# Cross-attention block on one core: value matmuls grouped by three chunks, the maximum as a 97th row, one copy of the mask

**Profiler page.** The page is one execution under the profiler, slowest core; times in us unless marked ns, Lnnn a source line. Parts: engine busy times, 40 slices in busy tenths (PEclk is TensorE's granted clock), DMA queues, the critical chain, the costliest instruction groups (busy, mean ns, idle before and its releaser), DMA issues. The chain is left out here.

```text
span 1223.3 us, 32276 instructions
## 1 busy us (share of the span) xinstructions
PE 1057.0 (86%) x10438; PEld 772.1 (63%) x10439; DVE 847.8 (69%) x2500; ACT 577.3 (47%) x1243; POOL 426.8 (35%) x427
## 2 busy tenths in 40 slices
PE   1499999999999999999999414999999999999372
PEld 1255566666656666666666213888888888888251
DVE  5676778777777777777777594566666666666268
ACT  2456666666666666666666201333333333333143
POOL 3232323232323323232331043244444444442155
PEclk9699999999999999999999656999999999999777
DMA  9645556556565556555553342111111111120595
GB/s 226 149 141 148 152 160 171 146 171 163 152 168 148 164 147 169 155 171 156 165 139 104 118 168 79 41 52 45 45 47 51 48 46 43 51 51 28 122 226 156
DMA packets 131794, 149.38 MB, mean 122 GB/s; under 512 B 37333, under 2 KB 117538, under 8 KB 130594
## 3 DMA queue, kind: packets, MB, share of 16 engines
q1 hardware_dynamic: 124002, 130.06, 38.8%
q0 software_dynamic: 6720, 18.36, 4.8%
q10 hardware_dynamic: 1024, 0.35, 0.2%
HBM read 94.03 MB, written 54.35 MB: 121 GB/s over the span
## 5 line engine op out<-in xcount | busy, mean ns | idle before, releaser
L577 DVE CUSTOM_DVE_ANT_0 sa<-sa,mask_add 112x375 f32<-112x375 f32 x512 | 270.3, 569 | 42.5 <-PE sa L744 41.5
L416 ACT ACTIVATE pt<-sb 125x448 f32<-125x448 f32 x384 | 208.4, 543 | 123.5 <-PE sb L759 119.5
L1279 ACT ACTIVATE g<-hb,b 128x256 f32<-128x256 f32 x280 | 117.4, 470 | 269.2 <-PE hb L1243 269.2
L744 PE MATMUL sa<-stack 96*112 96x375 f16 x512 | 166.8, 346 | 27.6 <-DMA stack<-spill 21.2
L1241 PE MATMUL hb<-xt,w1h 128*128 128x256 f16 x560 | 153.6, 274 | 1.7 <-DVE xt L1302 1.7
L1242 PE MATMUL hb<-xt,w1h 128*128 128x256 f16 x560 | 153.7, 274 | 0.0
L1243 PE MATMUL hb<-xt,w1l 128*128 128x256 f16 x560 | 153.6, 274 | 0.0
L1255 PE MATMUL yb<-w2h,hh 128*128 x560 | 152.6, 273 | 0.0
L1256 PE MATMUL yb<-w2l,hh 128*128 x560 | 152.6, 273 | 0.0
L1257 PE MATMUL yb<-w2h,hl 128*128 x560 | 152.6, 273 | 0.0
L1309 DVE CAST hh<-g 128x512 f16<-128x512 f32 x140 | 67.2, 480 | 122.9 <-ACT g L1279 122.9
(11 more groups left out here) (224 smaller groups left out, 2221.7 us busy)
## 6 DMA issues: line engine op xcount, KB each, us to landing
stack<-spill SPq DMA_DIRECT2D x192, 149.8 KB, 3.1
w_in<-in_w SPq DMA_DIRECT2D x32, 512.0 KB, 4.7
ct<-in_ctxT SPq DMA_DIRECT2D x32, 375.0 KB, 3.2
spill<-kh SPq DMA_DIRECT2D x64, 187.5 KB, 3.4
w_halves<-w_out SPq DMA_DIRECT2D x32, 256.0 KB, 3.3
spill<-qh SPq DMA_DIRECT2D x64, 112.0 KB, 2.4
y<-y SPq DMA_DIRECT2D x16, 448.0 KB, 12.9
spill<-kl SPq DMA_DIRECT2D x32, 187.5 KB, 3.4
```

The source lines that it names most:

```text
L416: nc.scalar.activation(pt[0:KC, n % 4, :], sbk[n % NS][0:KC, 0:HG * S], ACT.Exp, scale=SCORE_SCALE).then_inc(b_exp[n], 1)
L577: V.tensor_tensor_reduce(sa[h % NA][0:S, 0:T], sa[h % NA][0:S, 0:T], mask_add[:], 1.0, -3.0e38, ALU.add, ALU.max, top[:, u, h:h + 1]).then ...
L744: MM(sa[h % NA][0:S, 0:T], stack[:, u, h // 2, T + q:T + q + S], stack[:, u, h // 2, 0:T], start=True, stop=True).then_inc(a_scored[h], 1)
```

**Old kernel.**

| | us |
|---|---|
| time, median of 3 runs (1220.54 to 1228.93) | 1225.42 |
| the profiled execution's own time | 1225.27 |
| its span | 1223.3 |
| window 50 to 650 us (attention): PE busy | 580.24 |
| the same window: DVE busy | 459.80 |
| the same window: ACT busy | 391.16 |
| window 760 to 1150 us (experts): PE busy | 378.43 |

**Computes.**

```python
# x (32, 112, 256); ctx_1024 (32, 375, 256); mask (1, 1, 112, 375)
x = x + _L0_xattn_ref(_layernorm(x), ctx, ctx, mask, Wq, bq, ..., Wo, bo)
x = x + _L0_ffn_ref(_layernorm(x), router_w, router_b, w1, b1, w2, b2, ln_w, ln_b)

# _L0_xattn_ref, 16 heads of 16
scores = jnp.einsum('bhqd,bhkd->bhqk', q, k) * scale
scores = jnp.where(mask == 0, NEG_INF, scores)
probs = jax.nn.softmax(scores, axis=-1)
out = jnp.einsum('bhqk,bhkd->bhqd', probs, v)
out = out.transpose(0, 2, 1, 3).reshape(query.shape[0], -1, D_MODEL)
return out @ Wo.T + bo
# _L0_ffn_ref: 8 experts, the best 2 for each row, then a layer norm
```

**Modification.** The value matmuls of a head group are issued together, its three chunks in one burst, in slots 4, 7, 10 and 13; the ring `pt` grows from 4 to 6 buffers and `b_pv` counts groups instead of chunks. The negative maximum, divided by 2^15, is written into the query part of row 96 of `stack`, while the key part of that row holds 2^15, so that the score matmuls add it themselves. The operand of the mask matmul becomes one copy of the mask, without the row of the maximum, and is repeated over the heads by a broadcast access. The maxima are transposed by two matmuls (even and odd heads) instead of one, and the mask copies (one for each head, in both buffers) that ACT made ahead of the loop are gone.

```diff
@@ -43,7 +43,9 @@
 DV = DH + 1
 SLOTS = GROUPS * CH
 NA, NS = 3, 2
+RING = 2 * CH
 WS = 16.0
+TOP_UNIT = 2.0 ** 15
 SCORE_SCALE = 1.0 / (WS * WS * DH ** 0.5)
 MASKED = -float(2 ** 33)
 LN1_EPS = 1e-5
@@ -92,7 +94,7 @@
     ident = sb("ident", [P, P], F32)
-    sel = sb("sel", [KC + 1, P], BF16)
+    sel = sb("sel", [KC, P], BF16)
     parity = sb("parity", [P, 2], F32)
     wh = sb("wh", [P, 3, HALVES, D], F16)
     wl = sb("wl", [P, 3, HALVES, D], F16)
@@ -129,13 +131,13 @@
     ROW = T + 2 * S
-    stack = sb("stack", [96, 2, PAIRS, ROW], F16)
+    stack = sb("stack", [96 + 1, 2, PAIRS, ROW], F16)
     vt = sb("vt", [KC, 2, CH, H, DV], F32)
     top = sb("top", [S, 2, H], F32)
-    neg_top = sb("neg_top", [H, CH, S], BF16)
-
-    mb = sb("mb", [KC + 1, 2, H, CH, S], BF16)
-    pt = sb("pt", [P, 4, HG * S], F32)
+    neg_top = sb("neg_top", [PAIRS, 2 * S], F16)
+
+    mask_t = sb("mask_t", [KC, CH, S], BF16)
+    pt = sb("pt", [P, RING, HG * S], F32)
     ots = sb("ots", [P, GROUPS * S], F32)
     rsum = sb("rsum", [S, H, 1], F32)
     at = sb("at", [S, H, DH], F32)
@@ -176,7 +178,7 @@
     mask_q = borrow(S, T).bitcast(I32)
     mask_k = borrow(KC, CH, S).bitcast(I32)
     mk32 = borrow(KC, CH, S)
-    sel32 = borrow(KC + 1, P)
+    sel32 = borrow(KC, P)
     ones, keep_diag = borrow(S, P), borrow(S, S)
     stats1 = borrow(S, B, 6)
@@ -198,7 +200,7 @@
     loaded = {n: sem("ld_" + n) for n in ("x0", "x", "w", "small", "mask_k", "wo", "fixed")}
     prep = sem("prep")
     varied1, rooted1, mask_made = sem("varied1"), sem("rooted1"), sem("mask_made")
-    mb_set, bo_set, router_set = sem("mb_set"), sem("bo_set"), sem("router_set")
+    bo_set, router_set = sem("bo_set"), sem("router_set")
     diag = sem("diag")
     ready = sem("ready")
     turned_prep = sem("turned_prep")
@@ -217,10 +219,10 @@
     a_scored = [sem(f"a_scored{k}") for k in range(H)]
     a_top = [sem(f"a_top{k}") for k in range(H)]
     top_out = sem("top_out")
-    top_in = sem("top_in")
+    top_in, unit_set = sem("top_in"), sem("unit_set")
     b_scored = [sem(f"b_scored{k}") for k in range(SLOTS)]
     b_exp = [sem(f"b_exp{k}") for k in range(SLOTS)]
-    b_pv = [sem(f"b_pv{k}") for k in range(SLOTS)]
+    b_pv = [sem(f"b_pv{g}") for g in range(GROUPS)]
     ot_out = sem("ot_out")
     rs_out, at_out, att_out, xb_out, x2_out, st_out = (sem(n) for n in (
         "rs_out", "at_out", "att_out", "xb_out", "x2_out", "st_out"))
@@ -258,7 +260,7 @@
             sp.dma_start(dst, src).then_inc(loaded["small"], 16)
         sp.dma_start(X[:, 0:first, :], x_rows[:, 0:first, :]).then_inc(loaded["x0"], 16)
         sp.dma_start(ct[:, 0, :], t["ctxT"][0]).then_inc(ct_in[0], 16)
-        for dst, src in ((sel32, t["sel"]), (mask_k, t["mask_k"])):
+        for dst, src in ((sel32, t["sel"][0:KC, :]), (mask_k, t["mask_k"])):
             sp.dma_start(dst, src).then_inc(loaded["mask_k"], 16)
         sp.dma_start(ct[:, 1, :], t["ctxT"][1]).then_inc(ct_in[1], 16)
         sp.dma_start(X[:, first:B, :], x_rows[:, first:B, :]).then_inc(loaded["x"], 16)
@@ -383,6 +385,9 @@
                 nc.gpsimd.tensor_tensor(X[:, i - 2, :], X[:, i - 2, :], bo_all[:], ALU.add).then_inc(xb_out, 1)
             if isinstance(i, int) and i == -1:
                 split_context(1, 1)
+                pool.wait_ge(ct_lo, 2)
+                nc.gpsimd.memset(stack[96:97, :, :, 0:T], TOP_UNIT).then_inc(unit_set, 1)
+                pool.wait_ge(unit_set, 1)
             if split_next:
                 if not isinstance(i, int) or i >= 0:
                     split_context(i + 2, u)
@@ -409,11 +414,11 @@
                 if attend and n < SLOTS:
                     act.wait_ge(b_scored[n], i)
-                    if n >= 4:
-                        act.wait_ge(b_pv[n - 4], i)
+                    if n >= RING:
+                        act.wait_ge(b_pv[(n - RING) // CH], i)
                     elif not isinstance(i, int) or i >= 2:
-                        act.wait_ge(b_pv[n + SLOTS - 4], i - 1)
-                    nc.scalar.activation(pt[0:KC, n % 4, :], sbk[n % NS][0:KC, 0:HG * S], ACT.Exp,
+                        act.wait_ge(b_pv[(n + SLOTS - RING) // CH], i - 1)
+                    nc.scalar.activation(pt[0:KC, n % RING, :], sbk[n % NS][0:KC, 0:HG * S], ACT.Exp,
                                          scale=SCORE_SCALE).then_inc(b_exp[n], 1)
                 if n == 11 and norm:
                     act.wait_ge(done["X2"], i - 2)
@@ -456,7 +461,7 @@
                 if n == 7 and find:
                     act.wait_ge(done["V01"], i + 1)
                     if not isinstance(i, int) or i >= 2:
-                        act.wait_ge(b_pv[SLOTS - 1], i - 1)
+                        act.wait_ge(b_pv[GROUPS - 1], i - 1)
                     nc.scalar.activation(vt[:, u, 0:2, :, 0:DH],
                                          bank["V01"][0:KC, :].rearrange("p (c h d) -> p c h d", c=2, h=H),
                                          ACT.Copy, scale=1.0 / WS).then_inc(v_out[0], 1)
@@ -469,25 +474,20 @@
                     act.wait_ge(done["MT"], i + 1)
                     reached(act, top_in, i * 16)
-                    nc.scalar.mul(neg_top[:], bank["MT"][0:H, 0:S].unsqueeze(1).to_broadcast([H, CH, S]), -1.0).then_inc(top_out, 1)
+                    nc.scalar.mul(neg_top[:], bank["MT"][0:PAIRS, 0:2 * S], -1.0 / TOP_UNIT).then_inc(top_out, 1)
                     act.wait_ge(top_out, i + 1)
                     if not isinstance(i, int) or i >= 2:
                         act.wait_ge(b_scored[SLOTS - 1], i - 1)
-                    act.dma_start(mb[KC:KC + 1, u].rearrange("o h c s -> o h (c s)"),
-                                  neg_top[:].rearrange("h c s -> h (c s)")).then_inc(top_in, 16)
+                    if isinstance(i, int) and i == 0:
+                        act.wait_ge(unit_set, 1)
+                    act.dma_start(stack[96:97, u, :, T:ROW], neg_top[:]).then_inc(top_in, 16)
                 if n == SLOTS and attend:
-                    act.wait_ge(b_pv[SLOTS - 1], i)
+                    act.wait_ge(b_pv[GROUPS - 1], i)
                     reached(act, done["OT"], i - 1)
                     nc.scalar.copy(ots[:], ot[:, 0:GROUPS * S]).then_inc(ot_out, 1)
                 if n == SLOTS and isinstance(i, int) and i == -1:
                     split_context(1, 1)
-
-                    act.wait_ge(mask_made, 1)
-                    for k in range(2):
-                        nc.scalar.copy(mb[0:KC, k].rearrange("p h c s -> p h (c s)"),
-                                       mk32.rearrange("p c s -> p (c s)").unsqueeze(1).to_broadcast(
-                                           [KC, H, CH * S])).then_inc(mb_set, 1)
                 if n == SLOTS and split_next and (not isinstance(i, int) or i >= 0):
                     split_context(i + 2, u)
@@ -648,7 +648,7 @@
                     dve.wait_ge(loaded["mask_k"], 32)
                     tick(V.tensor_copy(sel[:], sel32))
                     tick(V.tensor_scalar(mk32, mask_k, 0.0, MASKED, ALU.is_equal, ALU.mult))
-                    V.tensor_tensor(mk32, mk32, keep[0:KC, :].unsqueeze(1).to_broadcast([KC, CH, S]),
+                    V.tensor_tensor(mask_t[:], mk32, keep[0:KC, :].unsqueeze(1).to_broadcast([KC, CH, S]),
                                     ALU.mult).then_inc(mask_made, 1)
                 if n == 11 and isinstance(i, int) and 0 <= i < len(PREPARED) - 2:
                     x_scales(i + 1)
@@ -741,7 +741,7 @@
                     if h < 2:
                         reached(pe, xt2_lo if h == 0 else lg_out, i - 3 if h == 0 else i - 4)
                 q = (h % 2) * S
-                MM(sa[h % NA][0:S, 0:T], stack[:, u, h // 2, T + q:T + q + S], stack[:, u, h // 2, 0:T],
+                MM(sa[h % NA][0:S, 0:T], stack[0:96, u, h // 2, T + q:T + q + S], stack[0:96, u, h // 2, 0:T],
                    start=True, stop=True).then_inc(a_scored[h], 1)
             def attend_scores(n):
@@ -753,25 +753,27 @@
                     pe.wait_ge(b_exp[n + SLOTS - NS], i - 1)
                 if n == 0:
                     pe.wait_ge(top_in, 16 * i)
-                MM(sbk[n % NS][:, 0:HG * S].rearrange("p (h s) -> p h s", h=HG), sel[:], mb[:, w, g * HG:(g + 1) * HG, c, :],
+                MM(sbk[n % NS][:, 0:HG * S].rearrange("p (h s) -> p h s", h=HG), sel[:],
+                   mask_t[:, c, :].unsqueeze(1).to_broadcast([KC, HG, S]),
                    start=True, stop=False)
                 for q in range(2):
                     last = MM(sbk[n % NS][:, 2 * S * q:2 * S * (q + 1)], stack[:, w, 2 * g + q, KC * c:KC * c + P],
                               stack[:, w, 2 * g + q, T:ROW], start=False, stop=(q == 1))
                 last.then_inc(b_scored[n], 1)
-            def attend_values(n):
-
-                g, c = divmod(n, CH)
-                pe.wait_ge(b_exp[n], i)
-                if n == 0:
+            def attend_values(g):
+
+                for c in range(CH):
```

(23 more changed lines are left out.)

**After the run.** Faster: a run takes 0.53% less time than it did.

| | before | after |
|---|---|---|
| time, median of 20 runs each | 1224.28 us | 1217.63 us |
| lowest and highest | 1218.25 to 1231.17 | 1213.81 to 1221.68 |
| span of the profiled execution | 1223.3 us | 1216.4 us |

The ratio is 0.9947, with a 95% interval of 0.993 to 0.9964. The change made the kernel 0.5% faster; the forecast was 1227 us against 1225.42, 0.13% slower.

What follows compares the result with a forecast made beforehand. PE's fixed order was taken to bound attention, busy 580 of 600 us, some 31 steps of 19.3 us. Slot delays, savings and transfers summed to +0.05 us a step, about 2 us, so 1227 us, 8 in 10 between 1208 and 1240.

Steps and rivals of the forecast that it cites:

- Bursts save drains, and the saving doesn't arrive: PE's value matmuls: eleven passages become four, 1.5 us a step, 48 us in all, mostly lost to waits for DVE and exponentials.
- The mask's setup copies are worth nothing: Ahead of the loop: the mask copies end while PE still waits for the first stacked operand, so removing them gains nothing.
- The wait for the maximum's transfer: Before the next scores: issued at 415.18, used at 418.32, 3.1 us later; the smaller transfer may give 0.05 us back.
- +0.05 us a step, 31 times: Whole pipeline: 0.3 - 0.8 + 0.4 + 0.1 + 0.1 - 0.05 = +0.05 us a step, about 2 us slower over 31 steps.

**Why the prediction was right about the step and wrong about the time.**

**The main cause.** The kernel became 6.65 us faster, 0.5%, because a collision between two engines went away. In the kernel before, a small copy on DVE (6 numbers a partition, 0.17 us) sometimes started just behind a subtraction of 1.61 us on POOL and then took 1.3 to 1.6 us. DVE's maxima came 1.4 us late, PE waited for them, and a step of the pipeline took 21.0 instead of 19.3 us. It happened when the first scores of a step were late because of the transfer of the maximum, or, on other chips, the first `find_max` because of the transfer of the stack: the copy waits behind them and the subtraction doesn't. The change works against it twice. The transfer of the maximum has more room (3.29 instead of 3.01 us from its issue to its use), and the subtraction itself starts later (5.10 instead of 4.95 us after the maxima are negated), as ACT's work ahead of it now waits for the last burst of value matmuls.

That the blocked copy costs the time is shown on another chip, where it is more frequent. Making POOL wait for the copy there took the kernel before from 1249.06 to 1231.51 us (ratio 0.9876, 0.9824 to 0.9927), as much as the change did on the same chip (1231.0 us, 0.9872, 0.9824 to 0.992); with the change and that wait together it took 1229.63 us. On the chip of the result this was not run. There it is read from one trace of each kernel: six slow copies, 6.8 us in all, before, and none after.

**Bursts save drains, and the saving doesn't arrive: right.** The prediction put a passage in and out of the value matmuls at 0.22 us, seven of them a step at 1.5 us, and said that waits for DVE and the last exponential would take it back. A burst of three holds PE 0.70 us instead of 3 x 0.41. PE's waits for DVE's maxima rose from 4.6 to 21.8 us between 50 and 650 us, those for the exponential from 0.3 to 16.6. PE's busy time in that window fell from 580.24 to 552.51 us, and no step became shorter for it: the regular step went from 19.33 to 19.47 us. That is +0.14 us where +0.05 was forecast, so the saving was taken back, and a little more. The Trainium skill, in "TensorEngine Tiling (Array Packing)", section Key Properties, says that changing the tiling mode drains TensorE. The trace agrees: the value matmuls are the only ones of these steps placed by column tiles, and each lone chunk costs 0.22 us over its own 0.19.

**The mask's setup copies are worth nothing: not disproved.** They were held to end while PE waits for the first stacked operand, and the trace before has them over at 36.8 us with PE idle until 39.9. In the changed kernel the first maximum was negated 1.07 us later (54.19 against 53.12 us), not sooner. The first step behind it was 2.9 us shorter (21.68 against 24.61 us); no run separates that from a transfer's chance, and in three executions of the changed kernel on other chips, two of them with an added wait of POOL, it was 23.0 to 25.0 us.

**The wait for the maximum's transfer: the step that failed.** The prediction read one step, in which the transfer was used 3.14 us after its issue, took it as typical, and booked 0.05 us a step for the smaller transfer. That step was a regular one. Landings ran from 1.9 to 4.2 us, so the loss was not in the typical step but in a tail: the waits of the first scores fell from 7.6 to 0.8 us in all, and with them went the steps of 21 us. Over 29 steps the kernel before lost 10.4 us above its regular step, 6.8 of them in six slow copies; the changed one lost 1.1. That is 0.32 us a step where 0.05 had been booked. The collision between the copy and the subtraction stood nowhere in the sum. Against the 9.3 us gained stand 29 x 0.14 = 4.1 us of longer regular steps: -5.2 us. The later start of the steps (+1.1) and the shorter first one (-2.9) bring it to -7.0, beside 6.9 between the two profiled spans and 6.65 between the medians.

**"+0.05 us a step, 31 times" was the wrong form of sum.** It multiplied one step. The trace before had told it: its 29 middle steps took 19.69 us on average, not 19.33, and this difference of 0.36 us a step, 10 us in all, is where the gain was. That the measured 1217.63 us lies inside the forecast range of 1208 to 1240 us is due to the width of the range; the gain by this path was not foreseen.

**What each part does.** On one chip, where the kernel before took 1249 us and had 18 copies over 1 us, the bursts alone gave 1243 us and 10 copies, the 97th row with its small transfer alone 1237 us and 5, both (with an added wait that held nothing back) 1225 us and 1. What they do to the two margins is read from the traces. From the issue of the transfer to its use, when nothing is late, there are 3.01 us before, 3.1 with either part alone and 3.29 with both. The subtraction starts 4.95 us after the negation before, 4.94 with the row, 5.04 with the bursts and 5.10 with both. How much each margin is worth, and how much the size of the transfer (3.5 instead of 10.5 KB), no run tells apart; the landings of the small transfer don't show in the trace.

**What to carry to other kernels.**

Before a regular step is costed, list the lengths of all the steps: if their mean is above the typical one, the difference is a term of its own, and a change that only shifts waits can gain or lose it. When one engine's tiny instruction shows a maximum nine times its median, look at what stands beside it on the other engines, and by how much it usually starts ahead of that. On one chip two added lines, which let the short one go first, were worth as much as a rework of three operands. And a saving between two instructions that already wait for another engine should be booked as about nothing, as the prediction did for the bursts.

**What was not expected of the hardware.**

A copy of 112 x 6 numbers on DVE took 172 ns in the median. When POOL's subtraction of 128 x 750 numbers (1.61 us) had started first, by 0.01 us or by 1.17, the copy ended within 0.04 us of the subtraction's end and took up to 1630 ns. When the copy was first, it kept its 0.17 us, and the subtraction lost at most 0.03 us (1.64 us when both started together). The Trainium skill, in "SBUF — State Buffer", section Who interferes with whom, says that DVE and GpSimd share a pair of ports as an exclusive lock, that a DVE copy can take it in its two-port modes, and that whoever issues first keeps it for the whole instruction. The traces agree. DVE's reductions from PSUM, which run beside the same subtraction, kept 0.54 to 0.59 us.

The same kernel took 1224 us on one chip and 1249 us on two others. The traces of the slower ones show longer waits for transfers in all (between 50 and 650 us the first `find_max` waited 11.2 us for the stack, against 4.2 on the first chip; 4.8 and 4.1 of these are one wait near the start), and 18 copies over 1 us instead of 5 in the one execution of the kernel before, with a wait of POOL that held nothing back, that was profiled there.
